# One graph layer on one core: the main part's 53 iterations written out, ten groups of places for gathered rows

### What does this kernel compute?

```python
h = jnp.maximum(_layernorm(x, axis=-1), 0.0)
x_j = h[src]
out = h @ W_root + bias
for r in range(8):
    m = (edge_type == r).astype(h.dtype)
    agg = jax.ops.segment_sum(x_j @ W[r] * m[:, None], dst, num_segments=n)
    cnt = jax.ops.segment_sum(m, dst, num_segments=n)
    out = out + agg / jnp.maximum(cnt, 1.0)[:, None]
return x + out
```

### What was edited?

The loop is taken out: all iterations are written out, with constant addresses and constant wait values, so the `settled` increments, the register arithmetic and the branch in `fold` go from them. The gathers read their indices straight from `src_i`. A gather now waits itself until the group that used its place before has been summed, and the places are 30 tiles, ten groups, all through, where the loop used 15. The copies `idx` (indices), `h_own` (own rows, in the main part) and `cnt_row` (counts) go: TensorE transposes own rows from `h_all` and counts from `ring`.

```diff
@@ -75,6 +75,8 @@
 VW = F + 4
 XG = 8
 AHEAD = LAG + 3
+FIRST = 2 * GROUPS
+DEEP = FIRST
 ZERO_CUTS = (0, 200, LIVE * BLK, SPAN + WINN)
...
-        idx = sb("idx", [P, IT], i32)
-        cnt_row = sb("cnt_row", [1, R, BLK])
...
@@ -302,13 +300,17 @@
-        def slot_at(i):
-
-            return IT if isinstance(i, int) and i in (1, 3) else 0
-
-        def uses_of(i):
-
-            return (i // 2 + 1) if isinstance(i, int) and i < AHEAD - 1 else i - 1
+        def user_before(g):
+
+            return g - FIRST if g < FIRST + DEEP else g - DEEP
+
+        def slot_of(t):
+
+            return t if t < FIRST * GT else (t - FIRST * GT) % (DEEP * GT)
+
+        def uses_to(t):
+
+            return 1 if t < FIRST * GT else (t - FIRST * GT) // (DEEP * GT) + (2 if slot_of(t) < FIRST * GT else 1)
 
         def from_x(i, q):
 
@@ -336,7 +338,7 @@
             for i in range(0, STATICS):
                 iteration(i)
             before_loop()
-            with eng.Fori(STATICS, ENDI) as i:
+            for i in range(STATICS, ENDI):
                 iteration(i)
             end()
 
@@ -482,39 +484,21 @@
             nc.gpsimd.memset(ones[:, :], 1.0).then_inc(ones_made, 1)
             nc.gpsimd.memset(ones_bf[:, :], 1.0).then_inc(ones_made, 1)
             nc.gpsimd.memset(flags_bf[:, :], LOOP_FLAG).then_inc(ones_made, 1)
-            def first_gathers(i):
-                for j in range(IT):
-                    g = i * GROUPS + j // GT
-                    if j % GT == 0:
-                        if g == XG:
-                            pool.wait_ge(h_stored, H_STORES)
-                        if g * GT == WHOLE:
-                            pool.wait_ge(src_ready, 1)
-                        if i >= 2:
-                            pool.wait_ge(group_summed, g - 2 * GROUPS + 1)
-                    slot, t = slot_at(i) + j, i * IT + j
-                    nc.gpsimd.indirect_dma_start(
-                        out=hg[:, slot, :], out_offset=None, in_=x if from_x(i, j // GT) else table,
-                        in_offset=bass.IndirectOffsetOnAxis(ap=src_i[:, t:t + 1], axis=0)).then_inc(gathered[slot], 16)
-
-            def gathers(i, n):
-                for j in range(n):
-                    if j % GT == 0:
-
-                        pool.wait_ge(idx_ready, (i - AHEAD + 1) * GROUPS + j // GT + 1)
-                        settled(pool)
-
-                    nc.gpsimd.indirect_dma_start(
-                        out=hg[:, j, :], out_offset=None, in_=table,
-                        in_offset=bass.IndirectOffsetOnAxis(ap=idx[:, j:j + 1], axis=0)).then_inc(gathered[j], 16)
-
             pool.wait_ge(src0_i, 1)
-            for i in range(AHEAD - 1):
-                first_gathers(i)
-            gathers(AHEAD - 1, IT)
-            with pool.Fori(AHEAD, ITERS - 1) as i:
-                gathers(i, IT)
-            gathers(ITERS - 1, TILES - (ITERS - 1) * IT)
+            for t in range(TILES):
+                g = t // GT
+                if t % GT == 0:
+                    if g == XG:
+                        pool.wait_ge(h_stored, H_STORES)
+                    if t == WHOLE:
+                        pool.wait_ge(src_ready, 1)
+                    if g in PART_GROUPS[1:]:
+                        pool.wait_ge(src_ready, PART_GROUPS.index(g) + 1)
+                    if user_before(g) >= 0:
+                        pool.wait_ge(group_summed, user_before(g) + 1)
+                nc.gpsimd.indirect_dma_start(
+                    out=hg[:, slot_of(t), :], out_offset=None, in_=x if g < XG else table,
+                    in_offset=bass.IndirectOffsetOnAxis(ap=src_i[:, t:t + 1], axis=0)).then_inc(gathered[slot_of(t)], 16)
 
 
             pool.wait_ge(flag_ready, 1)
...
-
-                act.wait_ge(group_summed, g + 1)
-                if isinstance(g, int) and g + ahead in PART_GROUPS:
-                    act.wait_ge(src_ready, PART_GROUPS.index(g + ahead) + 1)
-                settled(act)
-                nc.scalar.activation(idx[:, q * GT:(q + 1) * GT], src_i[:, bass.ds((g + ahead) * GT, GT)],
-                                     ACT.Copy).then_inc(idx_ready, 1)
 
             def loop_onehot(g, q, wait_for=None):
 
...
                 nc.scalar.activation(loop_far[:, :], iota[0:GT * SLOTS, :], ACT.Abs,
                                      bias=loop_key[:, bass.ds(g, 1)], scale=-1.0).then_inc(loop_far_ready, 1)
                 act.wait_ge(loop_far_ready, g + 1)
-                settled(act)
                 nc.scalar.activation(loophot[:, q, :], loop_far[:, :], ACT.Relu,
                                      bias=ones[0:GT * SLOTS, 0:1], scale=-1.0).then_inc(loophot_ready, 1)
-
-            def own(b):
-                if static(b):
-                    act.wait_ge(h_blocks_in, 16 * (LOADS * (len(BLK_CUTS) - 1) + 1))
-                else:
...
-                                     ACT.Copy).then_inc(own_h, 1)
 
             def own_to_sbuf(b):
                 if not static(b):
                     act.wait_ge(z_root, b)
-                    settled(act)
                 act.wait_ge(own_part_made, 2 * b + 2)
-                settled(act)
                 nc.scalar.activation(hT[:, :], ownT, ACT.Copy).then_inc(own_sb, 1)
 
-            def slot_of(b):
+            def ring_slot(b):
                 return bass.ds((b % RING) * BLK, BLK)
-
-            def take_counts(b, slot):
...
                 act.wait_ge(cnt_T, b + 1)
                 if not static(b):
                     act.wait_ge(inv_step, INV_STEPS * b)
-                settled(act)
                 nc.scalar.activation(cnt[:, :], cntT, ACT.Copy).then_inc(cnt_sb, 1)
 
             def clear(b, slot, a):
 
                 if a:
...
-                settled(act)
                 nc.scalar.activation(ring[:, a, :, slot], zeros[:, :].rearrange("p (r n) -> p r n", r=R),
                                      ACT.Copy).then_inc(slot_clear, 1)
 
             def iteration(i):
                 b = block_of(i, LAG)
-                slot = slot_of(b) if b is not None else None
+                slot = ring_slot(b) if b is not None else None
                 for q in range(GROUPS):
                     g = i * GROUPS + q
                     if from_x(i, q):
...
-                        stage(g - 1, (q - 1) % GROUPS, 2 * GROUPS)
                     if static(g):
                         loop_onehot(g, q, 1)
                     part_wait = PART_GROUPS.index(g + 1) + 1 if isinstance(g, int) and g + 1 in PART_GROUPS else None
                     loop_onehot(g + 1, (q + 1) % GROUPS, part_wait)
                     if b is not None:
-                        if q == 1:
-                            own(b)
-                        if q == 2:
-                            take_counts(b, slot)
                         if q == 3:
                             own_to_sbuf(b)
                         if q == 4:
@@ -730,11 +672,8 @@
                         keys_to_float(part_at(i, q, 3, 4))
 
             def end():
-                stage(EARLY - 1, GROUPS - 1, GROUPS)
                 loop_onehot(EARLY + 1, 1)
-                stage(EARLY, 0, GROUPS)
                 loop_onehot(EARLY + 2, 2)
-                stage(EARLY + 1, 1, GROUPS)
                 loop_onehot(EARLY + 3, 3)
                 loop_onehot(EARLY + 4, 4)
                 for q in range(2):
...
@@ -1518,11 +1456,11 @@
                     a, e = WINDOWS[j]
                     hot = onehot[:, t, 0:(e - a) * R]
                     pe.wait_ge(onehot_ready, i * IT + t + 1)
-                    slot = slot_at(i) + t
+                    slot = slot_of(i * IT + t)
                     if from_x(i, q):
                         pe.wait_ge(t_h_ready, i * IT + t + 1)
                     else:
-                        pe.wait_ge(gathered[slot], 16 * uses_of(i))
+                        pe.wait_ge(gathered[slot], 16 * uses_to(i * IT + t))
 
                     nc.tensor.matmul(both[:, 0, :, a:e], hg[:, slot, :], hot.rearrange("p (r n) -> p r n", r=R),
                                      start=(j == 0), stop=(j == n - 1), skip_group_check=True)
@@ -1536,17 +1474,18 @@
 
             def own_transpose(b):
 
-                pe.wait_ge(own_h, b + 1)
+                if static(b):
+                    pe.wait_ge(h_blocks_in, 16 * (LOADS * (len(BLK_CUTS) - 1) + 1))
                 if not static(b):
                     pe.wait_ge(term_added, terms_before(b - 1) + 1)
-                nc.tensor.transpose(ownT, h_own[0:BLK, :], ident[0:BLK, 0:BLK]).then_inc(own_T, 1)
+                nc.tensor.transpose(ownT, h_all[0:BLK, b, :], ident[0:BLK, 0:BLK]).then_inc(own_T, 1)
 
             def count_transposes(b):
-                pe.wait_ge(cnt_taken, b + 1)
+                at = (b % RING) * BLK
+                pe.wait_ge(summed, b + 1)
                 pe.wait_ge(own_sb, b + 1)
-                settled(pe)
                 for r in range(R):
```

(38 more changed lines are left out.)

### Where does the old version spend its time?

How to read it: one execution, slowest core, us unless ns; L and a number is a source line. 1 busy time by engine, 2 the same in 40 slices (tenths; PEclk the granted TensorE clock), 3 DMA queues, 4 the chain that set the end, 5 groups by cost and what they waited for, 6 DMA issues and landing times.

```text
span 1300.5 us, 20589 instructions
## 1 busy us (share of the span) xinstructions
PE 750.1 (58%) x4294; PEld 637.1 (49%) x4294; DVE 728.5 (56%) x2326; ACT 512.5 (39%) x1193; POOL 769.7 (59%) x821
## 2 busy tenths in 40 slices
PE   0265766467757763574656537656555566474557
PEld 0144655455646553553545436555455455463446
DVE  5556766566746654554555446454454544463558
ACT  4653444333343343433434434334244343333431
POOL 7365565656656565665566556665665655566651
PEclk9987867767668677676676777767767767677678
DMA  7373111111111111111111111111111111111110
GB/s 229 110 178 88 37 49 41 46 44 47 51 41 47 45 44 44 46 44 41 45 44 47 44 42 46 44 46 40 48 44 44 47 42 42 42 46 46 44 45 18
DMA packets 51563, 70.86 MB, mean 54 GB/s; under 512 B 13843, under 2 KB 36662, under 8 KB 51526
## 3 DMA queue, kind: packets, MB, share of 16 engines
q0 software_dynamic: 25632, 52.55, 14.2%
q1 hardware_dynamic: 25894, 17.90, 5.0%
HBM read 63.99 MB, written 6.40 MB: 54 GB/s over the span
## 4 chain that ended last, share of the span: by engine, by line
PE 29%; issue 23%; another core or an unknown queue 20%; DVE 17%; ACT 3%; DVEq 2%; ACTq 1%
PE acc L1527 14%; PE fin L1560 5%; DVE ring L1067 4%; DVE onehot L1053 3%; PE acc L1531 3%; PE acc L1534 2%; DVE x_all L1151 2%; PE zp L1549 2%; DVE fin L1103 2%; DVE blk L1109 1%; ACT loop_far L636 1%; PE zp L1568 1%; ACT loophot L640 1%; ACTq L331 1%
## 5 line engine op out<-in xcount | busy, mean ns | idle before, releaser
L507 POOL DMA_INDIRECT hg<-h_table,idx x741 | 707.8, 955 | 466.5 <-ACT idx L620 254.7
L1527 PE MATMUL acc<-onehot,hg 128*128 128x104 f32 (+2 forms) x1602 | 458.4, 406 | 95.6 <-issue 41.2
L1527 PEld LDWEIGHTS acc<-onehot,hg 128*128 128x128 f32 x1602 | 329.7, 255 | 141.9 <-issue 57.4
L1053 DVE TENSOR_SCALAR onehot<-iota,key_f 128x104 f32<-128x104 f32 (+2 forms) x801 | 237.1, 316 | 62.9 <-issue 42.9
L620 ACT ACTIVATE idx<-src_i 128x3 int32 (+1 forms) x247 | 49.0, 199 | 542.7 <-remote 423.9
L1549 PE MATMUL zp<-ident,cnt_row 1*116 1x1 f32 x400 | 44.2, 227 | 328.3 <-issue 234.6
L1067 DVE TENSOR_TENSOR ring<-ring,acc 128x512 f32 x267 | 181.0, 678 | 92.4 <-remote 60.4
L1531 PE MATMUL acc<-onehot,ones_bf 128*128 128x104 bf16 (+2 forms) x801 | 223.6, 279 | 7.1 <-issue 7.1
L1151 DVE SCALAR_TENSOR_TENSOR x_all<-fin,inv,x_all 116x128 f32 (+1 forms) x400 | 136.8, 342 | 155.0 <-remote 147.7
L1549 PEld LDWEIGHTS zp<-ident,cnt_row 1*116 1x116 f32 x400 | 41.3, 198 | 340.5 <-issue 340.5
L1560 PE MATMUL fin<-w_sb,blk 128*116 128x128 f32 x864 | 172.2, 350 | 15.7 <-issue 9.5
(11 more groups left out here) (150 smaller groups left out, 407.2 us busy)
## 6 DMA issues: line engine op xcount, KB each, us to landing
hg<-h_table,idx POOLq DMA_INDIRECT x741
out<-x_all SPq DMA_DIRECT2D x53, 58.0 KB
x_all<-in_x SPq DMA_DIRECT2D x7, 384.0 KB, 3.9
h_table<-h_all SPq DMA_DIRECT2D x7, 384.0 KB
h_all<-h_table SPq DMA_DIRECT2D x5, 504.0 KB
x_all<-in_x SPq DMA_DIRECT2D x5, 504.0 KB
hg<-h_table,src_i POOLq DMA_INDIRECT x36
w_sb<-in_L_gnn_W SPq DMA_DIRECT2D x1, 512.0 KB
```

Of the source, the lines that this page charges most:

```text
L507: nc.gpsimd.indirect_dma_start(out=hg[:, j, :], out_offset=None, in_=table, in_offset=bass.IndirectOffsetOnAxis(ap=idx[:, j:j + 1], axis=0 ...
L1053: nc.vector.tensor_scalar(onehot[:, t, 0:(e - a) * R].rearrange("p (r n) -> p r n", r=R), by_node[:, :, a:e], key_f[:, bass.ds(i * IT + t, ...
L1527: nc.tensor.matmul(both[:, 0, :, a:e], hg[:, slot, :], hot.rearrange("p (r n) -> p r n", r=R), start=(j == 0), stop=(j == n - 1), skip_gro ...
```

### How fast was the old version?

| | before |
|---|---|
| median of 3 runs, us | 1305.57 (1298.12 to 1307.88) |
| the profiled execution, us | 1302.24 |
| its span in the profile, us | 1300.5 |
| busy, us: PE / PEld / DVE / ACT / POOL | 750.1 / 637.1 / 728.5 / 512.5 / 769.7 |
| instructions | 20589 |
| moved by DMA | 70.86 MB, mean 54 GB/s |

### What happened to the run time?

New time over old: 0.948, so faster.

The change made the kernel faster by 5.2%: 1234.99 us (median of 10 runs, 1230.8 to 1239.51) against 1301.72 us (10 runs of the kernel before, 1298.12 to 1307.88), ratio 0.948, 95% interval 0.946 to 0.950. That is 67 us less. The forecast was 1085 us, with a range of 1030 to 1195. (The kernel before has 54 iterations, 35 of them in the loop; the 53 and 34 named above are each one short, which changes no reading here.)

What follows compares the result with a forecast made beforehand. The prediction took GpSimd's gathers, held up by a ring of waits, to bound the kernel. It summed 1305.6 - 254.7 = 1051 us if GpSimd never waits, allowed near 1150 if part of the stall stays, and took 1085 us, range 1030 to 1195.

Steps and rivals of the forecast that it cites:

- the 53 and 34 named above: Iteration counts in the forecast: 53 iterations of instructions to load if all are written out, 34 steps in the loop before.
- Direction and what bounds the kernel: Main part: GpSimd is the slowest steady worker, 15 gathers take 18.6 us; faster by over 1% had chance 0.88.
- GpSimd's 254.7 us of waiting for copied indices: Main part: GpSimd's idle time before gathers until ScalarE had copied the next three indices; 254.7 us, should mostly go.
- Ten groups ahead instead of five: Main part: GpSimd may run ten groups ahead instead of five, helping cut the ring of waits; no size of its own.
- The loop's share: Loop, 437.7 to 1238.6 us: it costs at most 1 us an iteration, about 35 us in all, inside the 254.7.
- ScalarE's shortened chain: ScalarE loses copies of indices, own rows and counts, which shortens what stands behind its waits; no size given.
- The fallback: If part of the stall is no matter of gathers, an iteration stays near 20 to 21 us, the time near 1150.
- the rival: Stall ends only when gathers in flight land; never-pausing GpSimd holds others up; about 1340 us; slower by over 1%: 0.07.
- the stall of VectorE and ScalarE: Before the change, VectorE sat 9.12 us and ScalarE 7.75 us, released around 613.6 us by something the rows didn't show.

### Why was the prediction wrong?

**The main cause.** The kernel gained 67 us instead of some 220 because indexed gathers don't run beside TensorE for free. While GpSimd has indexed gathers under way, TensorE's completions reach the other engines microseconds late: in the kernel after, the semaphore of an own-row transpose rose 6.3 us after the row's end on average, without gathers 0.01 us. With the gathers left out the kernel took 801.3 us; with as many bytes brought by plain loads that GpSimd issued, 813.4 us; with as many indexed gathers of a quarter of the bytes, 1234.4 us; with indexed gathers of the same 128 consecutive rows, 0.947 of the kernel before beside it, where the change is at 0.948. So it is neither the bytes, nor the scattered rows, nor GpSimd issuing a transfer as such. (Part of the fall to about 810 us is only that GpSimd's 18.3 us of gathers a block no longer set the pace; the late completions are what the forecast missed.)

**Direction and what bounds the kernel: right, as far as it went.** Faster was forecast with 0.88, and GpSimd's gathers do set the pace: 15 of them at about 1.22 us are 18.3 us of a block of 21.8 us.

**The step that failed: taking GpSimd's 254.7 us of waiting for copied indices as time that mostly goes.** The forecast subtracted them from 1305.6 us, which gave 1051 us if GpSimd never waits. But a wait of 178.3 us stayed, and 1235 - 178 = 1057 us: this one term is nearly all that separates the measured time from that sum. The copy was only the messenger. What GpSimd waited for, through ScalarE, was a group sum, and the sum was late because of GpSimd's own burst of gathers. With the copy gone GpSimd waits for the same sum directly, and the sum still comes after the burst: in 96 of its 100 waits the sum's last matmul had ended, by its row, before GpSimd's previous gather was through. In one block of the kernel after, the last gather of a burst ended at 728.19 us, TensorE's completions came through at about 730.0, and the next gather started at 730.25. A wait that the waiting engine itself causes isn't removed by shortening the path to it.

**"Ten groups ahead instead of five" was counted as help: it wasn't.** With only five groups of places from group 15 on and all else as after, the kernel took 1217.1 us, 0.933 of before (0.931 to 0.936), some 18 us less than with ten. The block takes 21.8 us either way, so depth buys nothing once GpSimd has filled its places. The 18 us lie at the start: the first block is finished at 126.7 us with ten groups and at 108.8 with five. The kernel before was also ten groups deep there and finished its first block at 121.0 us, so the change kept this cost and didn't bring it. That a deeper run of gathers holds TensorE up longer at the start fits these rows; no run takes it apart further.

**The loop's share: right in size and place.** At most 35 us were allowed for it, inside the 254.7 us. Writing the loops out alone gave 1274.8 us, 28 us less than before, and GpSimd's idle time ahead of its gathers fell by 25 us. The other 40 us came with the copies of indices, own rows and counts gone (a block took 22.6 us with the loops written out, 21.8 after); which of the three copies gave how much, no run shows. That ScalarE's shortened chain was worth something was said in the forecast; it had no term in the sum.

**The fallback and the rival.** The forecast allowed that part of the stall of VectorE and ScalarE, seen in the trace of the kernel before, "is no matter of gathers", and put 1150 us on it. It was the reverse: the long waits of VectorE for TensorE were gone when plain loads took the gathers' place, so the stall is a matter of gathers, but not of waiting for their data. The forecast's way to the other side, that the stall ends only when the gathers in flight have landed and a GpSimd that never pauses holds the others up, came closest to the mechanism; its 1340 us supposed that this would cost more than the waits before. The trace of the kernel before pointed to it: VectorE and ScalarE, both stalled, were let go at 613.6 us, 1.9 us after GpSimd's last gather had ended, by a releaser for which the profile had no instruction. That deserved more than a chance of 0.07 and a range that ends at 1195.

What isn't settled: by which path an indexed gather delays TensorE, and whether TensorE works late or only reports late. The Trainium skill, page "Perfetto Trace Analysis", section "Per-instruction lifecycle: what the profiler-reported window actually captures", says that the end of a TensorE row is estimated, from the instruction's size and a delay, rather than observed. The traces agree that it can't be relied on here: row end and semaphore lie 0.01 us apart without gathers and 6.3 us apart with them.

### What carries over to other kernels?

Before pricing a wait as removable, ask whether the engine that waits causes the lateness of what it waits for; a run with that engine's work left out (here 801 us), and the trace of that run, show it. If TensorE's rows end long before the instructions that wait for them start, and the releaser has no instruction, suspect what else is in flight, not the path of the wait. Where rows are gathered by index beside matmuls, count the gathers and not their bytes, and don't issue them deeper ahead than needed (here ten groups against five cost 18 us at the start and gained nothing later).

### What did the runs show of the hardware?

- An indexed gather of 128 rows keeps GpSimd busy for 955 ns, whether a row has 512 or 128 bytes (957 ns); a plain load of 128 rows of 512 bytes takes it 540 ns.
- TensorE's completions come in bunches while indexed gathers run. In the kernel after, 150 to 1150 us, the semaphore rises of TensorE that the trace holds (not all are in it) fall like this against the start of the latest gather. GpSimd's own waits end with such a rise, which favours the last line; that next to none fall between 1.25 and 2.0 us isn't explained by that.

```
us since the start of the latest gather   stretch, us   rises   per us
0 to 1.25 (GpSimd's row, next one close)  854           215     0.25
1.25 to 2.0 (no next one)                  70             4     0.06
2.0 to 4.0 (no next one)                   72           199     2.8
```

- Without indexed gathers TensorE was granted more of its clock (0.88 to 0.89 of full speed against 0.747), and its rows are shorter: the float32 products of the sums took 354 ns in the mean without gathers and 399 ns after the change. How much of the way from 1235 to about 810 us this is, no run separates.
